# An attention and mixture-of-experts kernel: expert blocks between the steps of the last attention turns

## The edit

Each engine takes single expert blocks into the last seven turns, three steps of each turn (after steps 1, 4 and 6), 19 blocks in all; the other 53 follow, unrolled, without the loop. The first 44 blocks are taken from a map of full blocks that VectorE computes in the last batch of the sweep from the counts of the first 52 tiles. A second map, of 28 blocks, is computed between later blocks, from all counts, less what the first map has covered. The tables now hold an offset for each block instead of four experts packed into one word, and four are loaded at a time. The low halves of the up weights are stored in place of the low halves of the fp32 words. The down product is fp32, on transposed fp32 weights, in place of high and low bf16 parts: VectorE's split of the activation and its sum of two halves fall away. Block rows are loaded into q_T's space, the maps use k_T's, relu and square use that of probs.

```diff
-WORD = 4
 UP_AHEAD = 2
+T_AHEAD = 3
+LD_AHEAD = 6
...
+    EARLY_G = 12
+    J1 = 4 * (EARLY_G + 1) - E
...
-        fc_lo = sb("fc_lo", [P, E, HID], BF16)
-        pj_hl = sb("pj_hl", [P, E, HC, 2, D], BF16)
+        pj_T = sb("pj_T", [P, E, HC, D])
...
+        def tail_turns(M, s):
+
+            if not isinstance(M, int) or M < NT:
+                return ()
+            if M == NT:
+                return {1: (-3, -2), 4: (-1,), 6: (0,)}.get(s, ())
+            return {n: (3 * (M - NT) - 2 + k,) for k, n in enumerate((1, 4, 6))}.get(s, ())
+
+        TAIL_LAST = 3 * (HT + 2)
+
+        def stages(j, *parts):
+
+            for f, ahead in parts:
+                if 0 <= j + ahead < NBLK:
+                    f(j + ahead)
...
+            def load(j):
+
+                k = j % BR
+                wait(sp, f_yf, j + 1 - BR)
+                base = sp.value_load(row_tab[0:1, j:j + 1], min_val=0, max_val=E * CAP)
+                sp.dma_start(b_in[:, k, :], rows_dram[bass.ds(base, P), :]).then_inc(f_ld[k], 16)
...
+                if final(b) and m == TB - 2:
+                    sp.wait_ge(s_scores, NS * TB * b)
+                    sp.wait_ge(f_m1, M1_STEPS)
+                    for k in range(PR):
+                        sp.wait_ge(s_sc[k], 16 * ((GT * (EARLY_G + 1) - 1 - k) // PR + 2))
+                    for j in range(LD_AHEAD):
+                        load(j)
+                for s in range(NS):
+                    for j in tail_turns(M, s):
+                        stages(j, (load, LD_AHEAD)) if j >= 0 else None
...
-            sp.wait_ge(f_map, FILL_STEPS)
+            sp.wait_ge(f_m2, FILL_STEPS)
             ends = nc.values_load_multi_w_load_instructions(
                 fill_i[0:1, :], engines=[mybir.EngineType.SP], min_val=0, max_val=E * CAP - P)[1]
             for e in range(E):
                 sp.dma_start(rows_dram[bass.ds(ends[e], P), :], filler[:]).then_inc(f_fill, 16)
-            sp.wait_ge(f_map, MAP_STEPS)
-            for k in range(PR):
-                sp.wait_ge(s_sc[k], 16 * (NT // PR + 1))
-            sp.wait_ge(f_fill, 16 * E)
-            for k in range(BR):
-                load(k, k)
-            with sp.Fori(1, NBLK // BR) as i:
-                for k in range(BR):
-                    load(BR * i + k, k)
+            for j in range(TAIL_LAST + 1, NBLK):
+                if j + LD_AHEAD == J1:
+                    sp.wait_ge(f_m2, M2_STEPS)
+                    for k in range(PR):
+                        sp.wait_ge(s_sc[k], 16 * (NT // PR + 1))
+                    sp.wait_ge(f_fill, 16 * E)
+                stages(j, (load, LD_AHEAD))
...
+            def finish_at(M, s):
+                for j in tail_turns(M, s):
+                    stages(j, (finish, 0))
...
                     norm_o(2 * M - 1, 1, mm // 4, 2 * (mm % 4) + 1, 0)
+                finish_at(M, 1)
                 both = cols(ta, r1)
...
+                finish_at(M, 4)
...
+                finish_at(M, 6)
                 if isinstance(b, int) and b == 0:
                     wait(pool, s_fw[m % 2], 16 * (m // 2 + 1))
-                    g.tensor_tensor(fc_lo[:, m, :], fc_sb[:, m, :], top(fc_sb[:, m, :]), ALU.subtract).then_inc(s_wlo, 1)
+                    g.tensor_tensor(halves(fc_sb[:, m, :])[:, :, 0], fc_sb[:, m, :], top(fc_sb[:, m, :]),
+                                    ALU.subtract).then_inc(s_wlo, 1)
...
+                stages(j, (copy_hT, T_AHEAD), (do_relu, UP_AHEAD), (square, UP_AHEAD))
...
-                        a.copy(pj_hl[:, m, :, 0, :], ps_m0[:].rearrange("p (j d) -> p j d", j=HC)).then_inc(s_pjc, 1)
+                        a.copy(pj_T[:, m, :, :], ps_m0[:].rearrange("p (j d) -> p j d", j=HC)).then_inc(s_pjc, 1)
...
                         square_qk(t, m % 2)
+                    for j in tail_turns(M, s):
+                        expert_turn(j)
...
-            def low_proj(e):
-                wait(dve, s_pjc, e + 1)
-                v.tensor_tensor(pj_hl[:, e, :, 1, :], ps_m0[:].rearrange("p (j d) -> p j d", j=HC),
-                                pj_hl[:, e, :, 0, :], ALU.subtract).then_inc(s_pjl, 1)
...
+            def early_map(u):
+
+                if u == 0:
+                    dve.wait_ge(s_lg, GT * (EARLY_G + 1) + 2)
+                    dve.wait_ge(f_tot, 1)
+                    v.tensor_copy(total_i[:], ps_m1[:, P:P + E]).then_inc(f_m1, 1)
+                if u == 1:
+                    dve.wait_ge(f_m1, 1)
+                    v.tensor_scalar(total_i[:], total_i[:], 7, None, ALU.logical_shift_right).then_inc(f_m1, 1)
...
+            def late_map(u):
+
+                if u == 0:
+                    dve.wait_ge(f_tot, 2)
+                    v.tensor_copy(total[:], ps_m1[:, P:P + E]).then_inc(f_m2, 1)
+                if u == 1:
+                    dve.wait_ge(f_m2, 1)
+                    v.tensor_tensor(fill_i[:], total[:], e_base[:], ALU.add)
+                    v.tensor_scalar_add(total_i[:], total[:], float(P - 1)).then_inc(f_m2, 2)
...
+            def finish(j):
+
+                k = j % BR
+                wait(dve, f_sc[j % 4], 16 * (j // 4))
+                wait(dve, f_ld[k], 16 * (j // BR + 1))
+                v.tensor_copy(tok_i[:, j % 4, :], b_in[:, k, TOK:TOK + 1])
+                wait(dve, f_D, j + 1)
+                v.tensor_tensor(y_g[:, j % 2, :], ps_s[:, 1, j % 2, 0:D], b_in[:, k, 2 * D:3 * D], ALU.mult
+                                ).then_inc(f_yg, 1)
+                wait(dve, f_yg, j + 1)
+                v.tensor_tensor(y_fin[:, j % 4, :], y_g[:, j % 2, :], b_in[:, k, D:2 * D], ALU.add).then_inc(f_yf, 1)
+
+            def expert_turn(j):
+                stages(j, (split_hT, T_AHEAD), (finish, 0))
...
+                    if final(b) and 3 <= m < 6:
+                        early_map(NS * (m - 3) + s - 4)
+                    for j in tail_turns(M, s):
+                        expert_turn(j)
...
-            def split_act(j, k):
-                wait(dve, f_sq, j + 1)
-                wait(dve, f_D, j - 1)
-                v.tensor_tensor(act2_lo[:, k % 2, :], act2[:, k % 2, :], top(act2[:, k % 2, :]), ALU.subtract
-                                ).then_inc(f_gL, 1)
-
...
+            for j in range(TAIL_LAST + 1, NBLK):
+                expert_turn(j)
+                late_map(j - TAIL_LAST - 1)
...
+            def load_offsets(j):
+
+                if j == 0:
+                    pe.wait_ge(f_m1, M1_STEPS)
+                if j == J1:
+                    pe.wait_ge(f_m2, M2_STEPS)
+                tab = exp_tab[0:1, j:j + HALF_GROUP]
+                regs = nc.values_load_multi_w_load_instructions(
+                    tab, engines=[mybir.EngineType.PE], min_val=0, max_val=2 * HID * (E - 1),
+                    skip_runtime_bounds_check_because="the table is clamped to E - 1 experts when it is written")[1]
+                for k in range(HALF_GROUP):
+                    offsets[j + k] = regs[k]
...
+            def up(j):
+
+                we = fc_flat[:, bass.ds(offsets[j], 2 * HID)].rearrange("p (n two) -> p n two", two=2)
+                if j == 0:
+                    pe.wait_ge(s_wlo, E)
+                wait(pe, f_hL, j + 1)
+                wait(pe, f_rl, j - 1)
+                for c4 in range(HC):
+                    for n in range(2):
+                        wc = we[:, c4 * P:(c4 + 1) * P, 1 - n]
+                        te.matmul(ps_s[:, 0, j % 2, c4 * P:(c4 + 1) * P], wc, top(hT[:, j % 2, :]),
+                                  start=(n == 0), stop=False)
+                        last = te.matmul(ps_s[:, 0, j % 2, c4 * P:(c4 + 1) * P], wc, hT_lo[:, j % 2, :],
+                                         start=False, stop=(n == 1))
+                last.then_inc(f_F, 1)
+
+            def down(j):
+
+                wd = pj_flat[:, bass.ds(offsets[j], 2 * HID)].bitcast(F32)
+                wait(pe, f_sq, j + 1)
+                wait(pe, f_yg, j - 1)
+                for c4 in range(HC):
+                    last = te.matmul(ps_s[:, 1, j % 2, 0:D], act2[:, j % 2, c4 * P:(c4 + 1) * P],
+                                     wd[:, c4 * D:(c4 + 1) * D], start=(c4 == 0), stop=(c4 == HC - 1))
+                last.then_inc(f_D, 1)
+
+            def expert_turn(j):
+                if j + T_AHEAD == 0:
+                    load_offsets(0)
+                stages(j, (turn_rows, T_AHEAD))
+                if (j + UP_AHEAD) % HALF_GROUP == 0 and 0 <= j + UP_AHEAD < NBLK - HALF_GROUP:
+                    load_offsets(j + UP_AHEAD + HALF_GROUP)
+                stages(j, (up, UP_AHEAD), (down, 0))
...
+                    if s == 3 and final(b) and m == 3:
+                        pe.wait_ge(s_dest, EARLY_G + 1)
+                        te.matmul(ps_m1[:, P:P + E], ones16[:], counted[:], start=True, stop=True).then_inc(f_tot, 1)
...
+                    for j in tail_turns(M, s):
+                        expert_turn(j)
...
-            def down(j, k):
-
-                e = experts[k]
-                wait(pe, f_gL, j + 1)
```

(192 more changed lines are left out.)

129 lines of the change are left out of this document (57 added, 72 removed).

## The program it belongs to

```python
h = _layernorm(x) * (1 + ca) + sa                      # x: 8 x 1024 x 128, fp32
x = x + ga * attn(h)                                   # 8 query heads of 64, one shared k and v head, softmax over 1024
h = _layernorm(x) * (1 + cb) + sb
logits = einsum('btd,ed->bte', h, router_w)            # 8 experts
expert_ids = argmax(softmax(logits))                   # one expert for each token
u = square(relu(einsum('btd,edh->ebth', h, expert_fc)))    # 128 -> 512
out_e = einsum('ebth,edh->ebtd', u, expert_proj)           # 512 -> 128
x = x + gb * (out_e of the chosen expert)
```

## Baseline

| | |
|---|---|
| median of 3 runs (lowest, highest) | 1455.52 us (1453.91, 1458.83) |
| profiled execution, its own time | 1452.56 us |
| span of the profiled execution | 1449.9 us |
| mean granted TensorE clock | 0.953 |
| TensorE busy | 1321.5 us, 91% of the span |
| VectorE busy | 1250.0 us, 86% |
| ScalarE busy | 910.0 us, 63% |
| GpSimd busy | 812.8 us, 56% |
| DMA | 77.19 MB, 53 GB/s mean |

### Profiler output for the unedited kernel

The page is one execution under the profiler, slowest core; times in us unless marked ns, Lnnn a source line. Parts: engine busy times, 40 slices in busy tenths (PEclk is TensorE's granted clock), DMA queues, the critical chain, the costliest instruction groups (busy, mean ns, idle before and its releaser), DMA issues.

```text
span 1449.9 us, 41245 instructions
## 1 busy us (share of the span) xinstructions
PE 1321.5 (91%) x13443; PEld 966.8 (67%) x13444; DVE 1250.0 (86%) x2806; ACT 910.0 (63%) x1575; POOL 812.8 (56%) x652
## 2 busy tenths in 40 slices
PE   3489999999999899999998999999999997389886
PEld 1256677677777677777776777777777775377775
DVE  4679999999999899999998999999998885577776
ACT  2366677676767666767676767777766662255553
POOL 2444466657575657575756575757574554234333
PEclk6599999999999999999999999999999996699998
DMA  2232221212121212121212121212120001433331
GB/s 56 59 66 56 56 60 36 57 33 53 42 59 33 54 30 59 33 55 40 54 31 55 37 56 31 52 40 53 31 51 23 25 20 52 125 102 101 100 100 51
DMA packets 138375, 77.19 MB, mean 53 GB/s; under 512 B 93721, under 2 KB 131758, under 8 KB 138176
## 3 DMA queue, kind: packets, MB, share of 16 engines
q1 hardware_dynamic: 131520, 57.58, 17.3%
q0 software_dynamic: 6656, 17.12, 3.3%
HBM read 34.96 MB, written 19.25 MB: 37 GB/s over the span
## 4 chain that ended last, share of the span: by engine, by line
PE 53%; DVE 21%; issue 16%; ACT 3%; POOL 3%; DMA 1%; DVEq 1%; SPq 1%; POOLq 0%; ACTq 0%
PE ps_s L1048 15%; PE ps_o L1163 9%; PE ps_o L1166 8%; DVE rest L848 7%; PE ps_m L1225 5%; PE ps_m L1058 4%; PE ps_s L1209 3%; PE ps_m L1092 2%; PE ps_s L1211 2%; DVE qs L772 2%; DVE qs L773 2%; DVE v_hl L765 1%; DVE st L711 1%; DVEq L279 1%; DVE ss L749 1%
## 5 line engine op out<-in xcount | busy, mean ns | idle before, releaser
L613 ACT ACTIVATE probs<-ps_s 128x1024 f32<-128x1024 f32 x512 | 523.8, 1023 | 216.5 <-PE ps_s L1048 215.2
L848 DVE TENSOR_TENSOR rest<-probs 128x1024 bf16<-128x1024 f32 x512 | 639.8, 1252 | 13.0 <-issue 9.8
L1163 PE MATMUL ps_o<-v_hl,probs 128*128 128x129 bf16 x4096 | 521.1, 220 | 14.9 <-DVE rest L848 8.0
L1048 PE MATMUL ps_s<-q_T,k_T 128*128 128x512 f16 x2048 | 527.4, 380 | 4.9 <-DMA q_T<-qs 3.3
L1166 PE MATMUL ps_o<-v_hl,rest 128*128 128x129 bf16 x4096 | 520.2, 220 | 1.5 <-issue 1.5
L1163 PEld LDWEIGHTS ps_o<-v_hl,probs 128*128 128x128 bf16 x4096 | 397.7, 98 | 111.4 <-DVE rest L848 39.3
L1166 PEld LDWEIGHTS ps_o<-v_hl,rest 128*128 128x128 bf16 x4096 | 401.1, 98 | 46.7 <-issue 0.3
L479 POOL TENSOR_TENSOR o_sum<-o_raw 128x256 f32<-128x256 f32 x128 | 147.3, 1151 | 269.6 <-ACT o_raw L640 269.0
L1048 PEld LDWEIGHTS ps_s<-q_T,k_T 128*128 128x128 f16 x2048 | 189.7, 100 | 130.5 <-issue 3.9
L474 POOL TENSOR_TENSOR rq<-zz,power 128x10 f32<-128x10 f32 x64 | 179.1, 2799 | 56.5 <-DVE zz L751 56.5
L459 POOL DMA_INDIRECT out_dram<-qkv,tok_i x72 | 70.7, 983 | 125.9 <-DVE qkv L1012 121.8
(11 more groups left out here) (162 smaller groups left out, 1862.2 us busy)
## 6 DMA issues: line engine op xcount, KB each, us to landing
probs<-routed_rows SPq DMA_DIRECT2D x72, 194.0 KB, 2.4
x_in<-in_L_attn_x_dram SPq DMA_DIRECT2D x66, 64.0 KB, 2.1
x_res<-in_L_attn_x_dram SPq DMA_DIRECT2D x64, 64.0 KB, 1.8
pay<-mod_rows SPq DMA_DIRECT2D x64, 64.0 KB, 3.1
pj_in<-n_L_ffn_expert_proj_dram SPq DMA_DIRECT2D x8, 256.0 KB, 4.0
fc_sb<-in_L_ffn_expert_fc_dram SPq DMA_DIRECT2D x8, 256.0 KB, 4.1
routed_rows<-filler SPq DMA_DIRECT2D x8, 194.0 KB, 3.2
rows_f<-mod_rows SPq DMA_DIRECT2D x8, 192.0 KB, 3.2
```

Source lines behind the costliest of these rows:

```text
L613: a.activation(probs[:, k % RING, :], ps_s[:, k % 2, :, :].rearrange("p k n -> p (k n)"), ACT.Exp).then_inc(s_exp, 1)
L848: v.tensor_tensor(rest[:, s % RING, :], pr, top(pr), ALU.subtract).then_inc(s_rest, 1)
L1048: last = te.matmul(ps_s[:, s2 % 2, jc, :], k_T[:, kp, part, ch * P:(ch + 1) * P], q_T[:, kp, half, h, :], start=(part == 0), stop=(part == 1))
L1163: te.matmul(o, top(probs[:, s1 % RING, :])[:, cols_], vv, start=(jj == 0 and jc == 0 and it % 2 == 0), stop=False, skip_group_check=True)
```

## Forecast, written ahead of the run

Behind the sweep, dependencies bound the kernel first, TensorE after. 33 us up to the 19th block + 7 for later blocks - 3 for gap and early map = 37 us, from 1455.5 to about 1416 us; range 1396 to 1434.

## Timing with the edit

The edit saved 3.3% of the run time.

The changed kernel takes 1407.68 us (median of four runs, 1405.11 to 1409.25) against 1454.86 us in the same comparison. The ratio is 0.9669, 95% interval 0.9645 to 0.9693: 47.2 us less. The profiled execution took 1406.63 us, its span is 1404.5 us.

The account below looks back on a forecast made before the run.

Parts of the forecast that it names:

- the gap behind the filler writes: Behind the filler writes, together with the early map in the last sweep: gives back some 3 us.
- The late pace: Last 53 blocks, behind the drain: 2.38 us for each block, 7 us less in all.
- the new loads of four offsets: Late blocks: register loads come every four blocks, without division; 2.38 us a block taken, 7 us less in all.
- the change of the down product: Expert blocks: fp32 costs TensorE the same, four fp32 products 0.95 us against 1.04 for the bf16 pair.
- The gain up to the 19th block: Drain and first 19 blocks: the 19th block ends near 1271 instead of near 1304, 33 us gained.
- A turn with three blocks: In the drain: 9.3 us a turn instead of 4.9, so 65 us for seven turns.
- VectorE's two steps: Expert blocks: VectorE loses two steps that TensorE did not wait for; no size given.
- The way to the other side: Drain: blocks and chain wait for each other, clock stays 0.50, 4.5 us a block, 1479 us; slower had chance 0.04.

## Looking back

### Why the prediction was right, and where its terms were off

The time fell as forecast, by 47.2 us to 1407.7 us, where 1416 us with a range of 1396 to 1434 had been predicted. The terms of the forecast add up to 37 us, the same stretches of the profiles to 45.4 us. That these are no further apart is partly luck: the late blocks saved 17.6 us more than forecast, and the gap behind the filler writes took 8.9 us more than forecast.

**The main cause is the shorter expert block.** With the blocks back in their old place, behind the drain, both maps and the filler writes, but in their new form, the kernel took 1418.6 us against 1454.5 us: 35.9 of the 46.8 us that the whole change brings. The first block came at nearly the same moment as before the change (1263.95 and 1263.10 us), and the 72 blocks then came every 2.03 us instead of every 2.50 us. The earlier start brings another 11 us net; moving the filler writes as well makes it 25 us (1393.3 us), so that more than half of what the new place gives was lost again in one wait. The old block in the new place was not run, so the shares are those of this order.

**The late pace was the term that failed most.** The prediction took 2.38 us for each of the last 53 blocks, 7 us less in all. Measured were 2.01 us over the last 49 against 2.50 before, 24.6 us less behind the 19th block. The step that failed was to let the new loads of four offsets cost nearly what the old register work at the heads of groups of eight cost, and to put the change of the down product at nothing. Putting the packed table back, and nothing else, gave 2.21 us and 1419.7 us: the unpacking of ten offsets on TensorE's sequencer is 0.20 us of each block. Putting the bf16 pair of the down product back gave 2.14 us. Putting the low up weights into their own tile gave 2.05 us, not clear of the noise. Together these are 0.37 of the 0.49 us; that they add up was not tried. For the other 0.12 us the trace of the kernel before has two candidates, and no run puts back either. TensorE was idle for 10.1 us at the heads of groups in these 49 blocks and for 5.2 us with the packed table put back, which is 0.10 us for each block; the loop, which the change unrolls, is one possible place and was not tried. And the granted clock fell to 0.50 for 3.4 us behind every second head; a group of eight took 21.05 us with such a stretch and 19.9 without, so three of them are some 3.5 us, or 0.07 us for each block. The group of 21.05 us from which the prediction took 2.4 us for a block is one of those with such a stretch.

**The gap behind the filler writes was the second.** Behind the writes of a filler block for each expert, some 3 us of loss were predicted, the early map's cost included; the distance of blocks 22 and 23 is 14.15 us instead of 2.22, a loss of 11.9 us. The prediction saw the writes but not that SyncE, which takes its instructions in order, would first wait 8 us for a step of the second map that VectorE does only at the 21st block, with the row loads of later blocks written behind that wait; TensorE stood idle for 10.0 us until such a load had landed. With one filler write at a time among later loads the kernel took 1393.3 us and the two blocks were 1.87 us apart. By the Trainium skill, page Trainium Kernel Development and Optimization, section Key Constraints, issuing from several engines only saves the sequencer's issue time, since the transfers share the same DMA engines. No run here issues them from another engine. In this trace the eight writes held SyncE for 4.28 us, and placing them elsewhere in the same queue was enough.

**The gain up to the 19th block was right in size, 32.5 us against 33, and not in kind.** The prediction set seven turns with three blocks each, 65 us, against drain, pause and 19 blocks one behind the other, and did not split the difference. The 19th block was forecast near 1271 and not near 1304; its mark lies at 1276.48 and 1308.94, so both ends came some 5 us late and that cancelled. The three places of the blocks split the gain: 7.5 us are the shorter blocks in the old place (the 19th at 1301.44 instead of 1308.94), 17.3 us are the pause for maps and filler writes that falls away (1284.13, blocks behind the drain), and only 7.65 us come from running between the drain's steps (1276.48). A turn with three blocks took 11.2 us, not 9.3, against 5.9 without (the forecast had taken 4.9, the shortest of five): 1.8 us for a block, hardly less than the 2.0 us that it takes alone. TensorE runs such turns at a clock of 1.00 instead of 0.50 (from 1210 to 1220), but every engine takes its instructions in order, and chain and blocks wait for each other: from 1203 to 1275 TensorE was idle for 15.3 us, 13.4 of them in waits for VectorE, for a step of the blocks (7.6) and for one of the chain (5.8).

**That VectorE's two steps, the split of the activation and the sum of two halves, were ones TensorE did not wait for held late and failed in the drain.** With the bf16 pair of the down product back, TensorE waited for nothing from 1340 to 1400 us; but the 19th block came 12.2 us later, since the two steps (0.68 and some 0.4 us) stand ahead of the chain's norms on VectorE and take 11.1 us of the chain of waits up to there. That pair with the interleaving was worse at the 19th block (1288.66) than no interleaving without it (1284.13).

**The way to the other side did not come.** A clock that stays at 0.50 and blocks at 4.5 us would have made 1479 us; with the blocks between the drain's steps the clock was 1.00 from 1200 to 1250; without them it was 0.50 from 1210 to 1250 in the kernel before, and 0.60 from 1203 to 1240 with all blocks behind the drain.

### What to carry to other kernels

Before moving work into a latency-bound stretch, measure how long one unit takes where it stands, and why: here the shorter block was worth 35.9 us and the move 11, or 25 with the filler writes in a better place. Work that is interleaved into a chain should be light on the engine that carries the chain, since a step that costs nothing in a throughput-bound stage can lengthen a chain; here two such steps of VectorE cost 12.2 us over 19 blocks. On an in-order queue, a wait for a late step stands in front of all that is written behind it; put such a wait where its step has long been done.

### What the hardware showed that was not expected

- Unpacking ten offsets from three words on TensorE's sequencer stops the products for up to 1.1 us at the head of a group (5.2 us at six heads), and costs 1.6 us for eight blocks by the distance of the blocks. Loading four ready offsets shows as 0.3 to 0.5 us in one block of four (mostly 2.26 to 2.50 instead of 1.97 us).
- Longer address work for each of eight weight slices was almost hidden: 2.05 us for a block instead of 2.01. In the kernel before, the slices' addresses took an addition of 32 ns and a register step of 69 ns (32 and 65 ns in the kernel that puts them back), in the changed kernel one step of 46 ns, and the products follow each other at 0.06 us.
- In the ten microseconds without a product the granted clock fell to 0.50, its level of 1.2 GHz: behind the hole the chain shows 0.11 us from one up product to the next and 1.69 us for a down product, later, at 1.00 or 2.4 GHz, 0.06 and 0.95. The Trainium skill, page TensorE: Matmul & The Clock Gate, section "Wait — 56ns, not 53.3ns?", states 106 to 107 ns and 55 to 56 ns from one such product of 128 columns to the next at 1.2 and 2.4 GHz; the up products agree with both.
